# A graph kernel on eight cores: the first list of rows is built behind mask 14, the last list's tables two rounds later

**Trace summary.** How to read it: one execution, slowest core, us unless ns; L and a number is a source line. 1 busy time by engine, 2 the same in 40 slices (tenths; PEclk the granted TensorE clock), 3 DMA queues, 4 the chain that set the end, 5 groups by cost and what they waited for, 6 DMA issues and landing times.

```text
span 227.8 us, 6552 instructions; the slowest of 8 cores (220.2 to 227.8 us)
## 1 busy us (share of the span) xinstructions
PE 190.3 (84%) x2540; PEld 163.3 (72%) x2540; DVE 180.8 (79%) x525; ACT 147.0 (65%) x302; POOL 116.1 (51%) x119
## 2 busy tenths in 40 slices
PE   0976994665998889995899999997979959999960
PEld 0312684554887779995699999997969959999640
DVE  3449790999359889999999999998869986779740
ACT  2378692295894008972587988886868847899210
POOL 8108560087881245488667866578545680222200
PEclk9999999566569999999999999999999988999976
DMA  6999999976999806998899999999999999410010
GB/s 143 284 324 329 324 346 213 403 246 190 290 292 334 328 12 190 320 351 338 218 357 299 323 332 326 323 339 326 315 322 321 341 323 319 166 43 4 0 40 25
DMA packets 8055, 58.78 MB, mean 258 GB/s; under 512 B 1387, under 2 KB 1644, under 8 KB 3485
## 3 DMA queue, kind: packets, MB, share of 16 engines
q0 software_dynamic: 5520, 40.96, 53.9%
q1 hardware_dynamic: 2482, 17.18, 23.9%
q10 hardware_dynamic: 18, 0.18, 0.4%
HBM read 62.01 MB, written 0.33 MB: 274 GB/s over the span
## 4 chain that ended last, share of the span: by engine, by line
PE 50%; DVE 22%; DMA 15%; issue 7%; SPq 2%; ACT 0%; ACTq 0%; DVEq 0%
PE psum L546 25%; DMA ring<-at_own 15%; PE psum L527 12%; DVE junk L969 5%; DVE masked_own L822 5%; PE psum L555 4%; PE psum L430 3%; DVE row_hot L880 2%; PE psum L419 2%; SPq L369 1%; PE psum L407 1%; PE psum L615 1%; DVE stats L805 1%; DVE listed L907 1%; DVE column_hot L872 1%
## 5 line engine op out<-in xcount | busy, mean ns | idle before, releaser
L713 ACT ACTIVATE masked<-psum 125x500 fp8e4<-125x500 f32 x150 | 83.6, 595 | 21.4 <-PE psum L527 17.0
L546 PE MATMUL psum<-first,masked 125*128 125x129 f16 (+1 forms) x1200 | 93.5, 221 | 0.0
L969 DVE SCALAR_TENSOR_TENSOR junk<-raw 125x1250 fp8e4<-125x1250 f32 x60 | 89.2, 1515 | 3.0 <-DMA raw<-adj_rows,half_index 2.9
L546 PEld LDWEIGHTS psum<-first,masked 125*128 125x128 fp8e4 x1200 | 75.0, 98 | 0.5 <-ACT masked L713 0.4
L527 PE MATMUL psum<-moving,raw 128*128 128x125 bf16 x600 | 58.2, 220 | 8.7 <-issue 5.6
L1202 POOL DMA_INDIRECT raw<-adj_rows,half_index x30 | 42.9, 1430 | 21.0 <-PE psum L527 10.6
L527 PEld LDWEIGHTS psum<-moving,raw 128*128 128x128 bf16 x600 | 42.4, 102 | 11.4 <-issue 6.4
L430 PE MATMUL psum<-first,masked_own 125*128 125x128 f16 (+1 forms) x400 | 35.0, 249 | 1.4 <-DVE masked_own L822 0.8
L430 PEld LDWEIGHTS psum<-first,masked_own 125*128 125x128 fp8e4 x400 | 30.3, 114 | 6.7 <-issue 3.9
L419 PE MATMUL psum<-raw 96*128 96x512 bf16 (+1 forms) x80 | 23.5, 393 | 11.9 <-DVE masked_own L822 11.7
L822 DVE SCALAR_TENSOR_TENSOR masked_own<-ring,psum 125x625 fp8e4<-125x625 f32 x25 | 19.5, 805 | 10.6 <-DMA ring<-at_own 5.8
(11 more groups left out here) (146 smaller groups left out, 203.2 us busy)
## 6 DMA issues: line engine op xcount, KB each, us to landing
ring<-at_own SPq DMA_DIRECT2D x5, 1562.5 KB, 22.8
raw<-at_own SPq DMA_DIRECT2D x2, 1562.5 KB, 27.4
x_all<-x_nodes SPq DMA_DIRECT2D x4, 640.0 KB, 19.3
at_keep<-at_own SPq DMA_DIRECT2D x1, 1562.5 KB, 13.0
raw<-y_t SPq DMA_DIRECT2D x1, 625.0 KB, 6.0
raw<-adj_rows,half_index POOLq DMA_INDIRECT x30, 15.6
x<-h_own SPq DMA_DIRECT2D x1, 320.0 KB, 41.6
ring<-y_nodes SPq DMA_DIRECT2D x1, 320.0 KB, 4.6
```

Source lines behind the costliest of these rows:

```text
L546: last = nc.tensor.matmul(sums_of(g)[:, 0:width], masked[0:ROWS, n % MASKED, b * G:b * G + P], first[0:ROWS, j, cols], start=j == 0 and wi ...
L713: nc.scalar.activation(masked[0:ROWS, n % MASKED, 0:GROUP], bank_of("group", n)[0:ROWS, 0:GROUP], ACT.Relu, saturate=False).then_inc(maske ...
L969: nc.vector.scalar_tensor_tensor(out=junk[0:G, k % 2 * PART:(k % 2 + 1) * PART], in0=entries, scalar=1.0, in1=entries, op0=ALU.is_equal, o ...
```

**Old kernel.**

| what | before |
|---|---|
| median of the runs | 230.69 us |
| the profiled execution's own time | 229.59 us |
| its span, slowest core (core 4) | 227.8 us (all cores 220.2 to 227.8) |
| busy: PE / DVE / ACT / POOL | 190.3 / 180.8 / 147.0 / 116.1 us |
| DMA | 58.78 MB, mean 258 GB/s |
| chain that ended last, by engine | PE 50%, DVE 22%, DMA 15%, issue 7% |
| chain, by line | L546 25%, ring<-at_own 15%, L527 12%, L969 5%, L822 5% |

**Task.**

```python
# x (5000,128), adj (5000,5000) 0/1, symmetric, ~4 ones per row; y one-hot (5000,16)
def layer0(input, A, h0, y):
    adj = A * (y @ y.T)                       # keep edges within a label
    adj = adj / maximum(sum(abs(adj), axis=1), 1e-12)
    return 0.9 * (adj @ input) + 0.1 * h0

def layer1(x, adj, weight, bias):
    support = adj @ x
    return relu(concatenate([x, support], axis=1) @ weight + bias)

h = maximum(layernorm(x), 0.0)
x = x + layer0(h, adj, h0, y)
h = maximum(layernorm(x), 0.0)
x = x + layer1(h, adj, weight, bias)
```

**Change tried.** The first list (list 0) is made at once: hot_part, hot_rows and finish_list stand behind mask 14 on VectorE instead of behind masks 16 and 18, and its matmuls stand ahead of the tenth own sum on TensorE (LIST_AT), with the own sums around it shared out anew (SUMS_FIRST). For the last list, VectorE only copies the places and values out of PSUM where hot_part stood (keep_places); its tables are made in rounds 2 and 3 (hot_part and check_places behind the third check of round 2, hot_rows behind the fourth check of round 3), its matmuls go at the head of round 5's sums into a free part of that group's sum bank, and finish_list stands in VectorE's round 6 instead of 2. TensorE's own support matmuls in round 2 wait for hot_read instead of the last copy of a list.

```diff
--- before.py
+++ after.py
@@ -53,6 +53,7 @@
     FIRST_PLACE = (0, 475, 1175)
     KEPT = max(hi - at for (_, hi, _), at in zip(PARTS[:-1], LISTED_FROM))
     BADS = 11
+    LAST_LIST_IN = 5
     WIDEST = max(n for _, _, n in PARTS)
     LISTED = sum(n for _, _, n in PARTS)
     REST = TILES - OWN_TILES
@@ -75,7 +76,8 @@
     Y_ROW = MASK_ROWS - y_t.shape[0]
     LABEL_ROWS = Y_ROW + C
     X_AFTER = (0, 1, 3, 3)
-    SUMS_FIRST = {7: 1, 8: 1, 9: 2, 10: 2, 11: 3, 12: 3, 13: 4, 14: 4, 15: 5, 16: 8, 17: 13, 18: 14}
+    SUMS_FIRST = {7: 1, 8: 1, 9: 2, 10: 2, 11: 3, 12: 3, 13: 4, 14: 4, 15: 5, 16: 6, 17: 12, 18: 14}
+    LIST_AT = 10
     CATCH_UP = 35
     SLOTS = 3
     NODE_SLOTS = 6
@@ -143,6 +145,7 @@
         bad = sb("bad", [P, BADS + CHUNKS + TILES + 1])
         need = sb("need", [P, REST], BF16)
         place = sb("place", [P, 3, REST])
+        pos = sb("pos", [P, REST])
         value = sb("value", [P, 3, REST])
         kept = sb("kept", [P, 3, KEPT])
         earlier_need = sb("earlier_need", [P, len(PARTS)], BF16)
@@ -210,6 +213,7 @@
         pos_ps = bank(7)[:, 0:REST]
         number_ps = bank(7)[:, REST:2 * REST]
         list_ps = bank(6)[:, 0:3 * LISTED]
+        last_list_ps = bank(4 + LAST_LIST_IN % 2)[:, BANK // 2:BANK // 2 + 3 * LISTED]
         first_sum_ps = bank(6)[:, BANK // 4:BANK // 4 + F + 1]
         product_ps = turn_ps + [sum_ps[LISTED % 2]]
         verdict_ps = sum_ps[(LISTED - 1) % 2][0:1, 0:1]
@@ -252,6 +256,7 @@
         needed = sem("needed")
         placed = sem("placed")
         hot_ready = sem("hot_ready")
+        hot_read = sem("hot_read")
         gathered_list = sem("gathered_list")
         list_ready = sem("list_ready")
         laid_out = sem("laid_out")
@@ -453,11 +458,13 @@
 
                 def list_part(k):
 
+                    to = last_list_ps if k == len(PARTS) - 1 else list_ps
+
                     lo, hi, n = PARTS[k]
                     at = 3 * sum(m for _, _, m in PARTS[:k])
                     pe.wait_ge(hot_ready, k + 1)
                     for t in range(LISTED_FROM[k] - OWN_TILES, hi - OWN_TILES):
-                        last = nc.tensor.matmul(list_ps[0:G, at:at + 3 * n], row_hot[0:ROWS, t, :],
+                        last = nc.tensor.matmul(to[0:G, at:at + 3 * n], row_hot[0:ROWS, t, :],
                                                 column_hot[0:ROWS, t, :, 0:n],
                                                 start=t == LISTED_FROM[k] - OWN_TILES, stop=t == hi - OWN_TILES - 1)
                     last.then_inc(gathered_list, 1)
@@ -492,6 +499,8 @@
                 for t in range(2, TILES + 1):
                     until = TILES if t == TILES else 0 if t < min(SUMS_FIRST) else SUMS_FIRST.get(t, t - (2 if t >= CATCH_UP else 4))
                     while sums < until:
+                        if sums == LIST_AT:
+                            list_part(0)
                         sum_own(sums)
                         sums += 1
                     if t < TILES:
@@ -499,8 +508,6 @@
                     if t == PARTS[0][1] + 1:
                         place_part(0)
                         number_part(0)
-                    if t == PARTS[0][1] + 3:
-                        list_part(0)
                     if t == PARTS[0][1] + 7:
                         number_part(1)
                     if t == PARTS[0][1] + 10:
@@ -540,6 +547,8 @@
                             pe.wait_ge(own_read, 1)
                         elif g > 1:
                             pe.wait_ge(x1_ready, g - 1)
+                        if g == LAST_LIST_IN:
+                            list_part(len(PARTS) - 1)
                     for b in range(SIDE):
                         j = q * SIDE + b
                         for width, cols in ((F + 1, slice(F, SUM)), (F, slice(0, F))):
@@ -582,12 +591,10 @@
                         continue
                     g, q = divmod(n, GROUPS)
                     add_up(n)
-                    if g == 2 and q == 1:
-                        list_part(2)
                     if g == 2 and q == 8:
 
                         pe.wait_ge(own_split, 1)
-                        pe.wait_ge(list_copied, len(PARTS))
+                        pe.wait_ge(hot_read, 1)
                         for a in range(OWN_TILES):
                             support(ROWS, a, at_keep16[:, a, :], a == 0, False)
                     if g > 2 and q == 1:
@@ -834,6 +841,17 @@
                             last = nc.vector.reduce_sum(earlier_need[0:ROWS, k:k + 1], need[0:ROWS, 0:lo - OWN_TILES], AX.X)
                     last.then_inc(needed, 1)
 
+                def keep_places(k):
+
+                    lo, hi, _ = PARTS[k]
+                    cols = slice(lo - OWN_TILES, hi - OWN_TILES)
+                    v.wait_ge(needed, k + 1)
+                    v.wait_ge(numbered, k + 1)
+                    v.wait_ge(placed, k + 1)
+                    for i, numbers in enumerate((tile_no, row_no, number_ps)):
+                        nc.vector.tensor_tensor(value[0:ROWS, i, cols], numbers[0:ROWS, cols], need[0:ROWS, cols], ALU.mult)
+                    nc.vector.tensor_copy(pos[0:ROWS, 0:cols.stop], pos_ps[0:ROWS, 0:cols.stop]).then_inc(hot_read, 1)
+
                 def hot_part(k):
 
                     lo, hi, n = PARTS[k]
@@ -843,25 +861,30 @@
                     a0, a, b = (place[0:ROWS, i, from_cols] for i in range(3))
                     each, base = (G, 0) if k == 0 else (n, FIRST_PLACE[k])
                     group = a if k == 0 else b
-                    v.wait_ge(needed, k + 1)
-                    v.wait_ge(numbered, k + 1)
-                    v.wait_ge(placed, k + 1)
-                    for i, numbers in enumerate((tile_no, row_no, number_ps)):
-                        nc.vector.tensor_tensor(value[0:ROWS, i, cols], numbers[0:ROWS, cols], need[0:ROWS, cols], ALU.mult)
-                    link(nc.vector.tensor_scalar(a0, pos_ps[0:ROWS, from_cols], -(base + (each - 1) / 2), 1.0 / each, ALU.add, ALU.mult))
+                    if k == len(PARTS) - 1:
+                        v.wait_ge(hot_read, 1)
+                        pos_of = pos
+                    else:
+                        pos_of = pos_ps
+                        v.wait_ge(needed, k + 1)
+                        v.wait_ge(numbered, k + 1)
+                        v.wait_ge(placed, k + 1)
+                        for i, numbers in enumerate((tile_no, row_no, number_ps)):
+                            nc.vector.tensor_tensor(value[0:ROWS, i, cols], numbers[0:ROWS, cols], need[0:ROWS, cols], ALU.mult)
+                    link(nc.vector.tensor_scalar(a0, pos_of[0:ROWS, from_cols], -(base + (each - 1) / 2), 1.0 / each, ALU.add, ALU.mult))
                     link(nc.vector.tensor_scalar(a, a0, ROUND, ROUND, ALU.add, ALU.subtract))
-                    link(nc.vector.scalar_tensor_tensor(out=b, in0=a, scalar=-float(each), in1=pos_ps[0:ROWS, from_cols],
+                    link(nc.vector.scalar_tensor_tensor(out=b, in0=a, scalar=-float(each), in1=pos_of[0:ROWS, from_cols],
                                                         op0=ALU.mult, op1=ALU.add))
                     numbers_of = value[0:ROWS, :, from_cols]
                     if k + 1 < len(PARTS):
                         numbers_of = kept[0:ROWS, :, 0:width]
                         nc.vector.scalar_tensor_tensor(out=numbers_of,
-                                                       in0=pos_ps[0:ROWS, from_cols].unsqueeze(1).to_broadcast([ROWS, 3, width]),
+                                                       in0=pos_of[0:ROWS, from_cols].unsqueeze(1).to_broadcast([ROWS, 3, width]),
                                                        scalar=FIRST_PLACE[k + 1] - 0.5, in1=value[0:ROWS, :, from_cols],
                                                        op0=ALU.is_lt, op1=ALU.mult)
                     if k > 0:
                         early = slice(0, from_cols.start)
-                        nc.vector.scalar_tensor_tensor(out=place[0:ROWS, 0, early], in0=pos_ps[0:ROWS, early], scalar=base - 0.5,
+                        nc.vector.scalar_tensor_tensor(out=place[0:ROWS, 0, early], in0=pos_of[0:ROWS, early], scalar=base - 0.5,
                                                        in1=need[0:ROWS, early], op0=ALU.is_gt, op1=ALU.mult,
                                                        accum_out=bad[0:ROWS, 2 + 2 * k:3 + 2 * k])
                     at = sum(m for _, _, m in PARTS[:k])
@@ -900,7 +923,8 @@
                     at = sum(m for _, _, m in PARTS[:k])
                     v.wait_ge(gathered_list, k + 1)
                     nc.vector.tensor_copy(entries_of[0:G, 3 * at:3 * (at + n)],
-                                          list_ps[0:G, 3 * at:3 * (at + n)]).then_inc(list_copied, 1)
+                                          (last_list_ps if k == len(PARTS) - 1 else list_ps)[0:G, 3 * at:3 * (at + n)]
+                                          ).then_inc(list_copied, 1)
```

(18 more changed lines are left out.)

**Forecast.** The prediction took VectorE's order to hold the first stage, with TensorE at a low clock and DMA limiting the last mask. It summed 5 us there and 1.5 us from the rounds to 6.5 us, giving 224.2 us, range 219.0 to 229.5.

**Effect.** The edit saved 3.8% of the run time.

| what | before | changed |
|---|---|---|
| median of the runs | 230.47 us | 221.37 us (221.17 to 221.87) |
| ratio, 95% interval | | 0.9619, 0.9575 to 0.9663 |
| span of the slowest core | 227.8 us (core 4) | 219.5 us (core 1) |
| busy: PE / DVE / ACT / POOL | 190.3 / 180.8 / 147.0 / 116.1 us | 187.4 / 178.0 / 146.9 / 118.8 us |

The change takes 9.1 us off, 3.8%. On another chip, later, it took 7.6 us off (ratio 0.9656, 0.9569 to 0.9743). Some executions fall into a slower state of the chip, and ratios with their intervals compare fast executions alone, while medians take them all, so a ratio need not be the quotient of two medians. Busy time went down by about 3 us on TensorE and on VectorE, the span by 8.3; the rest were waits. Here is the changed kernel's page, the chain that ended last by engine. Before, PE had 50% of it, DVE 22% and DMA 15%.

A forecast was written before the change was run, and what follows sets the result against it.

The forecast's parts named there:

- the main mechanism: First stage: VectorE's order holds it; most of about 8 us of list work moves into its idle 5.3 us.
- The spill behind the wait: First stage, VectorE: 1 us of list work spills behind chunk 3's landing, so mask 19 comes about 7 us sooner.
- What arrives at the last mask: End of first stage: TensorE at the low clock and DMA limit the gain there to 5 us.
- The sooner gathers: First gathers: they come sooner with the offset, ScalarE and the splits; no gain of their own was counted.
- Rounds 0 and 1: VectorE loses the last list's tables there, so up to 3 us of TensorE's idle time goes.
- Rounds 2 and 3: The last list's tables come back there, so 1.5 us is kept of up to 3 us.
- The way to a slower end: Early gathers take DMA from chunks 4 to 7, tables delay rounds 2 and 3: about 233.5 us; slower by over 1%: 0.08.

**Why the prediction was right, and which terms were mis-sized.**

The prediction was 224.2 us, 219.0 to 229.5, faster by over 1% with a chance of 0.78. Measured were 221.37 us, 3.8% less. The direction was right, and so was the main mechanism, the first list made in VectorE's wait; the gain was 9.1 us where the sum had 6.5, and the terms missed on both sides.

**The main cause.** The first list's work left VectorE's path. The loads of chunk 3, whose first tile is tile 15, left VectorE idle for 2.9 to 6.2 us behind mask 14, and the list was made only behind masks 16 and 18. Made in that wait, it takes from 33.14 to 38.16 us on core 1, and masks 15 to 19 take 5.2 us instead of 11.4. The last mask then starts at 74.6 instead of 81.5 us (median over the cores). With the first list's move alone, the last mask was at 74.6 us too and the kernel took 226.03 us beside 232.54 on the same chip. With the last list's move alone, the ratio was 0.9987 (0.9952 to 1.0021), no clear change.

**The spill behind the wait.** The prediction put about 8 us of list work into an idle stretch of 5.3 us and let 1 us spill past the landing of chunk 3; by its own figures 2.7 would be left over. By the median over the cores mask 15 starts at 39.2 instead of 39.1 us, so next to nothing spilled, though on two cores it came 2.1 and 3.6 us later. That it fitted was luck in part: the list is 8 us long only where it stood before, because GpSimd was at work beside it. These are the same instructions in the kernel before, core 1, with GpSimd's splits, the two TENSOR_TENSORs that take a strip of `wide` apart (start, us, engine):

```profile
44.51 1.28 DVE L907 TENSOR_TENSOR listed<-listed,entries_of 125x4 f32<-125x4 f32 x1
45.83 0.17 DVE L909 CAST index<-listed 125x4 uint32<-125x4 f32 x1
45.90 1.11 DVE L910 TENSOR_SCALAR unfilled<-listed 125x4 f32<-125x4 f32 x1
47.05 1.20 DVE L911 TENSOR_SCALAR unfilled<-unfilled 125x4 f32<-125x4 f32 x1
...
48.30 0.16 DVE L918 TENSOR_SCALAR codes_of<-entries_of 125x4 f32<-125x4 f32 x1
48.37 1.09 DVE L919 SCALAR_TENSOR_TENSOR codes_of<-entries_of 125x4 f32<-125x4 f32 x1
...
44.51 1.27 POOL L1173 TENSOR_TENSOR first<-wide,ones 125x512 f16<-125x512 f32 x1 [12.82 <-ACT wide L636]
45.85 1.13 POOL L1174 TENSOR_TENSOR first<-wide,first 125x512 f16<-125x512 f32 x1
46.95 1.26 POOL L1173 TENSOR_TENSOR first<-wide,ones 125x512 f16<-125x512 f32 x1
48.29 1.15 POOL L1174 TENSOR_TENSOR first<-wide,first 125x512 f16<-125x512 f32 x1
```

Four instructions on 4 elements a partition take 1.09 to 1.28 us, and each ends within 0.04 us of a split: L907 at 45.79 and the split at 45.78 us, L910 at 47.01 and 46.98, L911 at 48.25 and 48.21, L919 at 49.46 and 49.44. In the wait, with GpSimd idle, the same four take 0.15 to 0.17 us each. Together that is 4.7 against 0.6 us, so 4.1 of the 8 us of list work on this core were this block, and the prediction priced the list at its length beside GpSimd. On the three cores of the changed kernel where the list ran into GpSimd's splits again, its last part took 2.4 to 3.4 us instead of 1.3. Against this, mask 18 now waits 1.0 to 1.9 us for TensorE's label mask on all cores, which the prediction did not have: mask 19 is 6.1 us sooner and not 7. The Trainium skill, page "SBUF — State Buffer", section "Who interferes with whom", says that a VectorE instruction with two SBUF inputs contends with a GpSimd instruction that reads SBUF, that a VectorE instruction in a 2-port mode contends with GpSimd too, and that the loser blocks fully. The trace agrees for the forms with two SBUF inputs (L907, L919): the block lasts to the split's end and is no mere slowdown. Of the forms with one SBUF input, two were blocked here (L910, L911), and one that began with a split at 48.30 us (L918) took 0.16 us.

**What arrives at the last mask.** The prediction expected mask 19 about 7 us sooner and only 5 us of that at the last mask, as TensorE at the low clock and DMA would hold it. Mask 19 is 6.1 us sooner and the last mask 6.9. This term failed, in its size and in its reason: nothing was taken back, and the clock was not fixed. From mask 19 to mask 29 VectorE waited for nothing but TensorE's label masks for longer than 0.5 us, on every core, before and after; the granted clock there was 0.61 to 0.67 before, and 0.70 to 1.00 in the changed kernel; and the stretch took 13.8 us instead of 15.6. What TensorE does for one tile, before (core 4, 0.59 granted from 46 to 50 us) and in the changed kernel (core 1, 1.00 granted from 43 to 45 us):

```profile
47.63 0.73 PE L419 MATMUL psum<-raw 96*128 96x512 bf16 x2
48.15 1.28 PE L430 MATMUL psum<-first,masked_own 125*128 125x128 f16 x10
```

```profile
43.77 0.44 PE L424 MATMUL psum<-raw 96*128 96x512 bf16 x2
44.05 0.73 PE L435 MATMUL psum<-first,masked_own 125*128 125x128 f16 x10
```

How much of the 1.8 us is the clock's was not isolated. From mask 29 to the last mask the stretch takes 15.9 us instead of 15.6, core by core, and VectorE waited for a chunk in it on one core only, for 0.3 us. So DMA, busy as it was, held no more than that (in the second profile of the changed kernel, on another chip, one core waited 4.0 us).

**The sooner gathers.** The prediction saw them come sooner and priced them nowhere but as a danger to the chunk loads. That was a term put at nothing. With the gathers of groups 0 and 1 moved back behind all splits, the kernel took 225.31 us, where the changed kernel on the same chip took 221.74 and the kernel before 229.3. So gathers that start 14.3 us later cost 3.6 of the 7.6 us, and 4.0 us of the gain hold even with gathers that start 7.8 us later than in the kernel before. The change itself moved them by 6.8 us; what that is worth was not measured. Nor do the 3.6 us come from one place: DMA was busy 0.43 of the time from 50 to 60 us on core 1 and 0.97 in the changed kernel, rounds 2 to 6 took 44.5 instead of 41.2 us, and on three cores the last mask came later as well (78.3 to 81.4 us; 76.9 at most in the changed kernel).

**Rounds 0 and 1.** Up to 3 us of TensorE's idle time was to go. From the last mask to round 1 it takes 20.8 us instead of 24.0, so 3.2 us went. With the first list's move alone, round 1 took 10.1 us as before, and 8.5 in the changed kernel.

**Rounds 2 and 3.** Of this, 1.5 us were to stay. Rounds 2 and 3 take 18.0 us instead of 16.0, and round 6, where the last list is now finished, 8.6 instead of 7.4: 3.2 us given back, while rounds 4 and 5 got 0.5 us shorter. What the first stage and rounds 0 and 1 had ahead, 10.1 us, is 7.4 at round 6, so 0.5 is left beside the first stage's 6.9. Alone the move gave no clear change. By these profiles the term was too large by about 1 us. By the times it may have been right: the first list's move alone took off 2.8%, both together 3.4 and 3.8% on other chips, which leaves 0.6 to 1.0% or 1.4 to 2.3 us. This stays open.

**The way to a slower end.** The prediction's way to a slower kernel was that the early gathers take DMA from the chunk loads and the last mask stays where it was. It came 6.9 us sooner, and VectorE's waits for chunks were 0.3 us on one core.

Added up by the median over the cores, 6.9 + 0.5 = 7.4 us stand at round 6 and 7.9 us at round 14. The slowest core's span fell by 8.3 us and the timed median by 9.1 (7.6 on the other chip). So some 1.2 us of the 9.1 do not show on the middle core, and their cause stays open.

**What to carry to other kernels.**

Look for the longest wait of an in-order engine and ask which block of work written behind it is ready ahead of it; its price there can be far under its price where it stands, if another engine is at rest. Follow what such a block releases: here two more engines and the first gathers hung on it, and starting those gathers 14.3 us later cost 3.6 us of a gain of 7.6. Work that is moved to rounds where the same engine is just as full may be only lent: the 3.2 us won by it in two rounds were given back in three others. And compare a core with itself, or all cores: DMA's share in the stretch before the gathers could go on was 0.26 on core 4 and 0.52 on core 1 of one and the same execution.

**What the runs showed of the hardware.**

- Four small VectorE instructions of 0.15 to 0.17 us took 1.09 to 1.28 us beside GpSimd's TENSOR_TENSOR, ending with it.
- One tile's label mask and own sum took TensorE 0.73 and 1.28 us in a stretch granted 0.59, near 1.2 GHz, and 0.44 and 0.73 us in one granted 1.00, which is 2.4 GHz.
- TensorE's granted clock over 30 to 70 us was 0.70 to 0.83 on the eight cores before and 0.83 to 0.91 in the changed kernel. On core 4 before, TensorE had waited 3.4 us for VectorE up to 40.3 us, and the 10 us from 40 on were granted 0.54, so they ran at 1.2 GHz for nearly all of that time. How much of the gain is the clock's was not isolated.
- Holding a DMA issue on GpSimd held ScalarE too, for 12.0 us, by the splits behind it in GpSimd's order.
